# Soft mixture-of-experts tail: slot outputs per expert and eight batches, moved within SBUF to rows of expert and slot

**Trace summary.** One profiled execution on the slowest core, in us unless ns is written; L12 is line 12 of the kernel. 1 busy time (PEld: TensorE's weight loads), 2 busy tenths in 40 slices (PEclk: granted clock), 3 DMA queues, 4 the chain that ended last, 5 costly groups with the idle time before them and its releaser, 6 DMA issues. The chain is left out here.

```text
span 538.5 us, 9651 instructions
## 1 busy us (share of the span) xinstructions
PE 479.6 (89%) x3880; PEld 343.8 (64%) x3880; DVE 277.3 (51%) x579; ACT 190.5 (35%) x383; POOL 168.4 (31%) x148
## 2 busy tenths in 40 slices
PE   6689989999996999988998968969797778999997
PEld 3277765566552688776877857847585556874444
DVE  1775124454342885433134678747966784006555
ACT  0143142344332452433141034464224576324342
POOL 0002543322200343705200034325763451007773
PEclk9859999999999699997998989896999799999999
DMA  7990000445580500009327458208000401500111
GB/s 272 316 405 2 1 0 1 156 189 218 213 319 5 172 0 1 1 3 341 128 80 280 110 192 235 50 16 345 32 2 0 158 0 34 193 9 21 41 40 60
DMA packets 21741, 62.52 MB, mean 116 GB/s; under 512 B 2112, under 2 KB 3648, under 8 KB 19520
## 3 DMA queue, kind: packets, MB, share of 16 engines
q1 hardware_dynamic: 21696, 61.90, 33.2%
HBM read 50.35 MB, written 11.53 MB: 115 GB/s over the span
## 5 line engine op out<-in xcount | busy, mean ns | idle before, releaser
L1639 POOL TENSOR_TENSOR so_lo<-so,so_hi 128x512 fp32r<-128x512 f32 x28 | 35.2, 1291 | 45.8 <-ACT so_hi L1717 45.8
L1730 DVE TENSOR_TENSOR so<-bank,M 128x512 f32<-128x512 f32 x32 | 22.1, 692 | 38.7 <-PE bank L1674 35.5
L1072 POOL TENSOR_TENSOR sc<-sc,hsmax 128x512 f32<-128x512 f32 x16 | 16.7, 1043 | 77.8 <-DVE hsmax L1162 77.8
L547 PEld LDWEIGHTS bank<-ident,ctx 128*128 128x128 f32 x256 | 27.8, 141 | 8.2 <-issue 7.0
L547 PE MATMUL bank<-ident,ctx 128*128 128x128 f32 x256 | 30.1, 275 | 1.6 <-PEq L268 0.9
L606 DVE COPY ctxT<-bank 128x512 f32<-128x512 f32 x32 | 21.9, 688 | 17.5 <-PE bank L547 17.2
L1717 ACT ACTIVATE so_hi<-so 128x512 fp32r<-128x512 f32 x32 | 20.2, 633 | 30.1 <-DVE so L1730 25.5
L531 POOL TENSOR_SCALAR mask_bias<-mask 128x512 f32<-128x512 uint8 x8 | 11.9, 1490 | 59.1 <-DVE sm L612 45.2
L558 PE MATMUL bank<-ctxT,QT 128*64 128x512 f32 x128 | 29.2, 598 | 1.1 <-ACT ctxT L641 1.1
L575 PE MATMUL bank<-ctx,probT 128*64 128x512 f32 x128 | 28.9, 593 | 0.7 <-ACT probT L651 0.7
L1662 PE MATMUL bank<-SI,WR 128*128 128x256 f32 x128 | 27.9, 380 | 1.4 <-PEq L1475 1.4
(11 more groups left out here) (241 smaller groups left out, 1122.6 us busy)
## 6 DMA issues: line engine op xcount, KB each, us to landing
ctx<-in_ctx SPq DMA_DIRECT2D x16, 1024.0 KB, 7.0
scr_c2p<-qp SPq DMA_DIRECT2D x8, 576.0 KB, 7.1
scr_p2c<-qp SPq DMA_DIRECT2D x8, 576.0 KB, 6.4
c2p<-scr_c2p SPq DMA_DIRECT2D x8, 512.0 KB, 4.2
p2c<-scr_p2c SPq DMA_DIRECT2D x16, 256.0 KB, 5.3
WR<-in_w SPq DMA_DIRECT2D x1, 4096.0 KB, 15.9
X<-in_x SPq DMA_DIRECT2D x1, 2048.0 KB, 11.1
AT<-in_w SPq DMA_DIRECT2D x1, 2048.0 KB, 10.2
```

Of the source, the lines that this page charges most:

```text
L547: last = pe.transpose(turn_banks[i % 4][:, k * P:(k + 1) * P], ctx[t % 3][:, b, k, c * P:(c + 1) * P], ident[:, :])
L1072: pool.tensor_tensor(pairs, pairs, smax[t % 2][:, 8 * k:8 * k + 8].unsqueeze(2).broadcast_to([P, 8, S]), ALU.subtract).then_inc(shifted, 1)
L1639: eng.tensor_tensor(so_lo[n % NSO][:, :], so[n % NSO][:, :], so_hi[n % NSO][:, :].bitcast(F32), ALU.subtract).then_inc(ready, 1)
L1730: dve.tensor_tensor(so[n % NSO][:, :], bank[g][:, :], b2x[:, g, :], ALU.add).then_inc(so_ready, 1)
```

**Timings so far.**

| what | us |
|---|---|
| median of 3 runs | 545.5 |
| the profiled execution's own time | 540.38 |
| its span, first to last instruction | 538.5 |
| 453 to 483 us (first products): TensorE busy | 27.99 of 30 |
| 483 to 538 us (second products, combination): TensorE busy | 52.25 of 55 |
| the same stretch: VectorE, ScalarE, GpSimd busy | 30.34, 20.25, 35.19 |

**Reference program.**

```python
# x: 16 batches x 64 tokens x 512; 16 experts x 16 slots; w1 512x128 and w2 128x512 for each expert
logits = einsum('bnd,des->bnes', x_unit * scale, mu_unit)
dispatch = softmax(logits, axis=1)                                       # over the 64 tokens
combine = softmax(logits.reshape(B, N, E * S), axis=-1).reshape(B, N, E, S)   # over all 256 slots
slot_in = einsum('bnd,bnes->besd', xn, dispatch)
h = gelu(einsum('besd,edh->besh', slot_in, w1) + b1)
slot_out = einsum('besh,ehd->besd', h, w2) + b2
out = x + einsum('besd,bnes->bnd', slot_out, combine)
```

**Patch.** SI is laid out by expert, with eight batches side by side for each slot. Expert by expert, one loop does the first products, Gelu, the split of the hidden values and of w2 into high and low halves, and two groups of slot outputs (128 rows of slot and batch, half = eight batches) by three fp32r products each. w2 and its bias go through four buffers each. A DMA within SBUF moves each group of slot outputs from 128 partitions (slot and batch) to the 16 partitions of its expert's slots. When experts 0 to 7 and 8 to 15 are complete, tiles are combined by plain fp32 products without zeros, two batches in two column groups of 64. The routing loop turns two blocks of combine weights for a tile where it turned four, on GpSimd with one instruction for two, and no longer splits them. The diff, cut (POOL is GpSimd, dve VectorE, act ScalarE, pe TensorE, sp the DMA queue; `load_w2` fills `W2[:, e % NW, :]`):

```diff
-    SI = sb("SI", [P, NC, E, B, SL])
+
+    SI = sb("SI", [P, E, NC, 2, SL, 8])
...
+    NW = 4
+    W2 = sb("W2", [P, NW, D])
...
+    def load_w2(sp, e):
+        sp.dma_start(W2[:, e % NW, :], a["w2"][e]).then_inc(w2_loaded[e % NW], 16)
+
+    combT = sb("combT", [P, T, 2, P])
...
+                    pool.tensor_scalar(cn[t % 2][:, :], ce[t % 2][:, :], crec[:, t:t + 1], None, ALU.mult
+                                       ).then_inc(cn_ready, 1)
...
+                    b = 2 * t + k % 2
+                    copy(SI[:, :, c:c + 2, b // 8, :, b % 8].rearrange("p e c s -> p c e s"),
...
-                    if 1 <= t <= T:
-                        dve.wait_ge(comb_hi_ready, t)
-                        dve.tensor_tensor(combT_lo[:, t - 1, :, :], c_bank[:, :].rearrange("p (g n) -> p g n", g=EG),
-                                          combT_hi[:, t - 1, :, :].bitcast(F32), ALU.subtract).then_inc(combT_ready, 1)
...
+    so2 = [[over("so2_00", [P, 8, D], "AT", 0, F32), over("so2_01", [P, 8, D], "XN", 0, F32)],
+           [over(f"so2_1{half}", [P, 8, D], "SI", half, F32) for half in range(2)]]
+    so = [over(f"so{i}", [P, D], "LG", i, F32) for i in range(NSO)]
+    b2x = [over(f"b2x{i}", [P, D], "M2", i, F32) for i in range(NW)]
...
+            for e in range(NW):
+                load_b2(e)
+            for n in range(2 * E):
+                e, half = n // 2, n % 2
+                sp.wait_ge(so_ready, n + 1)
+                sp.dma_start(so2[e // 8][half][SL * (e % 8):SL * (e % 8 + 1), :, :], so[n % NSO][:, :]
+                             ).then_inc(so_moved[n % NSO], 16)
+                if half and e + NW < E:
+                    load_w2(sp, e + NW)
+                    load_b2(e + NW)
...
+            def hidden(e):
+                if e >= 2:
+                    pe.wait_ge(h_ready, e - 1)
                 for c in range(NC):
...
+                    last = pe.matmul(h_banks[e % 2][:, 0:B * SL], W1[:, e, c, :], SI[:, e, c, :, :, :],
                                      start=(c == 0), stop=(c == NC - 1))
                 last.then_inc(h_done, 1)
...
+
+            def slot_outputs(e):
+                pe.wait_ge(w2_hi_ready, e + 1)
+                pe.wait_ge(h_hi_ready, e + 1)
+                for half in range(2):
+                    n, cols = 2 * e + half, slice(P * half, P * half + P)
+                    dst = so_banks[n % 4][:, :]
+                    if n >= 4:
+                        pe.wait_ge(so_ready, n - 3)
+                    pe.matmul(dst, Hs_hi[e % 2][:, cols], W2_hi[:, e % NW, :], start=True, stop=False)
+                    pe.wait_ge(w2_lo_ready, e + 1)
+                    pe.matmul(dst, Hs_hi[e % 2][:, cols], W2_lo[:, e % NW, :], start=False, stop=False)
+                    pe.wait_ge(h_lo_ready, e + 1)
+                    pe.matmul(dst, Hs_lo[e % 2][:, cols], W2_hi[:, e % NW, :], start=False, stop=True
+                              ).then_inc(so_done, 1)
+
+            def combine(t, k):
+                for b in range(2):
+                    last = pe.matmul(y_banks[t][64 * b:64 * b + 64, :], combT[:, t, k, 64 * b:64 * b + 64],
+                                     so2[k][t // 4][:, 2 * (t % 4) + b, :], start=(k == 0), stop=(k == 1))
+                if k:
+                    last.then_inc(y_done, 1)
+
+            pe.wait_ge(w1_loaded, 16)
+            for e in range(E + 1):
+                if e < E:
+                    hidden(e)
+                if e:
+                    slot_outputs(e - 1)
...
+            for i in range(NSO):
+                pe.wait_ge(so_moved[i], 16 * E // NSO)
+            for t in range(4):
+                combine(t, 0)
+            for i in range(NSO):
+                pe.wait_ge(so_moved[i], 16 * 2 * E // NSO)
+            for t in range(4):
+                combine(t, 1)
+            pe.wait_ge(so_ready, 2 * E)
+            for t in range(4, T):
+                combine(t, 0)
+                combine(t, 1)
...
+            for e in range(E):
+                pool.wait_ge(w2_hi_ready, e + 1)
+                pool.tensor_tensor(W2_lo[:, e % NW, :], W2[:, e % NW, :],
+                                   W2_hi[:, e % NW, :].bitcast(F32), ALU.subtract).then_inc(w2_lo_ready, 1)
...
+                if e >= 2:
+                    act.wait_ge(h_lo_ready, e - 1)
+                act.activation(Hs[e % 2][:, :], h_banks[e % 2][:, 0:B * SL], ACT.Gelu, bias=b1c[:, e:e + 1]
                                ).then_inc(h_ready, 1)
...
+                act.wait_ge(h_ready, e + 1)
+                if e >= 2:
+                    act.wait_ge(so_done, 2 * (e - 1))
+                act.activation(Hs_hi[e % 2][:, :], Hs[e % 2][:, :], ACT.Copy).then_inc(h_hi_ready, 1)
...
+            def high_weights(e):
+                dve.wait_ge(w2_loaded[e % NW], 16 * (e // NW + 1))
+                if e >= NW:
+                    dve.wait_ge(so_done, 2 * (e - NW + 1))
+                    dve.wait_ge(w2_lo_ready, e - NW + 1)
+                dve.tensor_copy(W2_hi[:, e % NW, :], W2[:, e % NW, :]).then_inc(w2_hi_ready, 1)
+
+            for e in range(NW):
+                high_weights(e)
+            for e in range(E + 1):
+                if e < E:
+                    dve.wait_ge(h_hi_ready, e + 1)
+                    if e >= 2:
+                        dve.wait_ge(so_done, 2 * (e - 1))
+                    dve.tensor_tensor(Hs_lo[e % 2][:, :], Hs[e % 2][:, :], Hs_hi[e % 2][:, :].bitcast(F32),
+                                      ALU.subtract).then_inc(h_lo_ready, 1)
+                if e:
+                    v = e - 1
+                    dve.wait_ge(b2x_loaded[v % NW], 16 * (v // NW + 1))
+                    for n in (2 * v, 2 * v + 1):
                         dve.wait_ge(so_done, n + 1)
                         if n >= NSO:
...
+                            dve.wait_ge(so_moved[n % NSO], 16 * (n // NSO))
+                        dve.tensor_tensor(so[n % NSO][:, :], so_banks[n % 4][:, :], b2x[v % NW][:, :], ALU.add
                                           ).then_inc(so_ready, 1)
+                    if v + NW < E:
+                        high_weights(v + NW)
+            for t in range(T):
+                dve.wait_ge(y_done, t + 1)
+                dve.tensor_tensor(fin[t][:, :], y_banks[t][:, :], X[:, t, :], ALU.add).then_inc(fin_ready, 1)
```

More of the change, by code:

```diff
@@ L1429, in phase_routing_and_experts @@
                               w1_loaded, stored, out):
-    SI = sb("SI", [P, NC, E, B, SL])
+    SI = sb("SI", [P, E, NC, 2, SL, 8])
     W1 = WR[:, :, :, :].rearrange("p a c n -> p (a c n)").rearrange("p (e c n) -> p e c n", e=E, c=NC)
-    W2 = [XN[:, :, :], AT[:, :, :].rearrange("p c n -> p (c n)").rearrange("p (e n) -> p e n", e=8)]
-    w2 = a["w2"].rearrange("e h d -> h e d")
+    NW = 4
+    W2 = sb("W2", [P, NW, D])
     b1c = sb("b1c", [P, E])
-    w2_loaded = sem("w2_loaded")
+    w2_loaded = [sem(f"w2_loaded{i}") for i in range(NW)]
     b1_loaded = sem("b1_loaded")
-    b2_loaded = sem("b2_loaded")
-    combT_hi = sb("combT_hi", [P, T, EG, P], F32R)
-    combT_lo = sb("combT_lo", [P, T, EG, P], F32R)
+    def load_w2(sp, e):
+        sp.dma_start(W2[:, e % NW, :], a["w2"][e]).then_inc(w2_loaded[e % NW], 16)
+    combT = sb("combT", [P, T, 2, P])
     with ExitStack() as rt:
@@ L1444, in rb @@
             return rt.enter_context(nc.sbuf_tensor(name, shape, dt))
-        ce = [over(f"ce{u}", [P, EG, 4, SL], "M2", u, F32) for u in range(2)]
+        ce = [over(f"ce{u}", [P, ES], "M2", u, F32) for u in range(2)]
         le = [over(f"le{u}", [P, 4, S], "M2", 2 + u, F32) for u in range(2)]
-        c_bd = [over(f"c_bd{u}", [P, EG, 4, 2, SL], "M2", 2 + u, F32) for u in range(2)]
+        cn = [over(f"cn{u}", [P, ES], "M2", 4 + u, F32) for u in range(2)]
         dT = [rb(f"dT{u}", [P, ES]) for u in range(2)]
@@ L1455, in phase_routing_and_experts @@
         lt_banks, d_bank, c_bank, si_banks = bank[0:2], bank[2], bank[3], bank[4:8]
-        bd_zero = sem("r_bd_zero")
         ce_ready = sem("ce_ready")
         crec_ready = sem("crec_ready")
-        cbd_ready = sem("cbd_ready")
+        cn_ready = sem("cn_ready")
         comb_turned = sem("comb_turned")
@@ L1470, in phase_routing_and_experts @@
         dT_ready = sem("dT_ready")
-        comb_hi_ready = sem("comb_hi_ready")
         si_done = sem("si_done")
@@ L1478, in _ @@
                 sp.dma_start(b1c[:, :], a["b1c"]).then_inc(b1_loaded, 16)
-                sp.dma_start(W2[1], w2[:, 8:16, :]).then_inc(w2_loaded, 16)
+                for e in range(NW):
+                    load_w2(sp, e)
             @block.gpsimd
             def _(pool):
-                for u in range(2):
-                    pool.memset(c_bd[u][:, :, :, :, :], 0.0).then_inc(bd_zero, 1)
-                pool.wait_ge(bd_zero, 2)
                 for t in range(T):
@@ L1515, in turn_combine @@
                 def turn_combine(t):
-                    pe.wait_ge(cbd_ready, 2 * (t + 1))
+                    pe.wait_ge(cn_ready, t + 1)
```

(78 more changed lines are left out.)

**Effect.** The kernel now needs 12.6% more time.

The changed kernel takes 609.15 us (median of 4 runs, 605.65 to 612.9) where the kernel before takes 544.06 us in the same comparison (541.62 to 545.55). The ratio on record, taken from fast runs of both alone, is 1.126 with a 95% interval of 1.119 to 1.132; these two medians alone give 1.120. The profiled execution's span is 609.1 us at a mean granted TensorE clock of 0.893 of full speed, against 538.5 us at 0.946.

What follows compares the result with a forecast made beforehand. VectorE's round trips for w2 were taken to bound the expert loop: start at 450 us, 6 us to the first addition, eleven turns (81), about 28 us for the end, span near 565 us; predicted 572 us, range 550 to 597.

Steps and rivals of the forecast that it cites:

- The chain that was forecast: Expert loop: after an expert's bias additions VectorE stands twelve times for a whole round trip of the w2 load.
- the trip of a load behind the two moves: Expert loop: w2 load queued behind two output moves into only 16 partitions, taken as 5 us.
- the 28 us for the end: After the turns: the last four experts, the combination and the store, about 28 us.
- the 565 forecast: Whole profiled span: to end near 565 us instead of 538.5, about 27 us later.
- the start of the first products: Start of the expert loop: at 450 us instead of 454.5.
- A turn: Expert loop: load 5 us, w2 split 0.6, low half 0.4, two additions of 0.69; about 7.4 us where TensorE needs 3.1.
- Routing: Routing loop: VectorE loses one instruction of 0.69 us per tile; with the wait ahead of it, 5 us less in all.
- The start of the experts: From the start of the first products to the first bias addition: 6 us.
- TensorE's sum of 64 us for 77: Expert products: first ones kept, second ones 96 one-pass products (22 us), combining about 14 us; some 64 us for 77.
- The strongest way to the other side: Expert loop: load lands in 2 us even behind the moves, turn 4.4 us, span about 532 us, time 539 us.
- The row that the 2.0 us came from: DMA profile row: taken as loads of 256 KB landing in 2.0 us into an idle queue.

**Why the prediction was right in its direction and wrong in its size.**

The forecast was 572 us (550 to 597), slower; measured were 609 us. The chain that was forecast is the one that held. What failed is the price of the transfers in it: the trip of a load behind the two moves was taken at 5 us and took 6.7, and the pace of the moves after the last load, left out of the 28 us for the end, gives 15.5 of the 18 us by which the end ran over. The writes of the slot inputs SI to their new, spaced addresses had no price either. The profiled span is 609.1 us for the 565 forecast: the turns give 15 us of that, the end 18, the start of the first products 8.7 (458.7 us for 450), and the way from there to the first turn 2.2.

- **The main cause.** VectorE, after the two bias additions of an expert, next asks for w2 of four experts on, which the DMA queue loads only after that very addition; and the load lands late because it queues behind two moves within SBUF that write only 16 neighbouring partitions. VectorE waits 82.0 us in twelve such trips and TensorE follows it. The forecast rested on this chain, and it holds: asking two experts later, with every transfer left in place, took the time from 609 to 583.5 us; moves of the same size into all 128 partitions (which leaves the slot outputs in the wrong places, so it tells of time alone) took it to 560.5 us; both together to 529.3 us, 2.3% below the kernel before (1.6 to 2.9), with TensorE busy for 43.6 of 44 us of the expert loop.
- **A turn: 7.4 us said, 8.75 us measured.** VectorE's own part was about right (2.0 us from landing to the end of the second addition; 2.4 was said). The trip was taken as 5 us, near a row of loads into 64 partitions (5.3 us); it was 6.7 us: 0.6 for the issue of the second move and 6.0 to 6.6, on average 6.1, from the load's issue to its landing. Over eleven turns the sum was short by 15 us. With moves to 128 partitions the load lands in 3.0 us.
- **The end: 28 us said, 46 us measured.** I had put it together for the last four experts without the pace of the moves. With no loads left to wait for, the last eight moves follow each other at about 2.35 us, the additions wait for their buffers, and the combination stands for 10.8 us until the last move has landed. With the moves sent to all partitions and nothing else changed, the time from the last load's issue to the end fell from 45.2 to 29.7 us; with VectorE asking two experts later and nothing else changed it stayed at 45.1; with both it was 26.6 us, near the 28 forecast. So 15.5 us of these 18 are the same slow move in a second place.
- **On the path into 16 partitions** the Trainium skill, "SBUF — State Buffer", section "Door 1: The DMA port swizzle", says that partitions 0 to 15 reach 4 of 16 DMA ports, for about 109 GB/s at best. The trace agrees within 3%: 256 KB (262,144 bytes) in 2.35 us are 112 GB/s. The measured 2.35 us stands by itself, and so does what moves into every eighth partition, sixteen still but not neighbours, took: 3.8 us to landing for 6.0.
- **Routing: 5 us off said, 1.6 us on measured.** The removed subtraction did go, but the SI writes, 32 bytes apart now, went from 0.68 to 1.08 us on VectorE and from 12.8 to 23.8 us in all on ScalarE, which was then busy without a gap: 3.84 us a tile for 3.91. I had not priced the new addresses at all. With SI laid out so that neighbouring values are written again, and the first products reading in steps instead, a tile took 3.06 us and routing 32.0 us, 4.7 less than before: without the steps the 5 us would have come about. The same section of the Trainium skill says that consecutive accesses to the same 16-byte line run at full rate and that four fp32 values is how far one can step for free; a step of eight that slows the writes agrees with it.
- **The start of the experts** took 8.2 us to the first addition for 6 said, with the first 16 product instructions in 5.1 us at a granted clock of 0.72 and a table load of 1.28 us on ScalarE.
- **TensorE's sum of 64 us for 77 was not what failed.** At the full clock, which the run with both edits shows, the new expert loop is 3.12 us a turn (3.1 said) and the combination 14.2 us (14 said). In the changed kernel the granted clock was 0.75 over the turns, which cost little or nothing there, where TensorE waited anyhow, and about 2.6 us at the end (48 combining instructions in 13.2 us at a granted clock of 0.80, in 10.5 at 1.00 with both edits).
- **The strongest way to the other side**, a load landing in 2 us behind the moves, did not come near: 6.0 us. The row that the 2.0 us came from is a store of the output, not a load. In the runs the kernel came out faster than before only with both edits, when VectorE did not wait and the moves were quick.

**What to carry to other kernels.**

When a buffer is refilled in a loop, look at which engine releases the refill and which engine's next instruction waits for it; if it is the same one, every turn holds a whole round trip, and look whether the buffers let it ask later: two turns later saved 26 us here and moved no transfer. Price a DMA by the partitions that it writes as well as by its bytes, and remember that what queues behind it pays too. When a layout is turned for one reader, price both sides of it: here each order made some engine step through memory, and each step cost between 57% (a VectorE write, 687 to 1081 ns) and 90% (a ScalarE write, 595 to 1128 ns), with 60% for a TensorE read at the full clock (379 to 608 ns).

**What the runs showed that I had not expected.**

- A step costs TensorE as a reader too: fp32 products of 256 columns, read in steps of 64 bytes, took 608 ns for each instruction at the full clock, where they took 379 ns with neighbouring values. At half the clock the two orders took the same 3.6 us for eight.
- A transfer into all partitions pays for a slow one ahead of it: the w2 load went from 3.0 to 6.0 us when only the moves ahead of it were narrowed, and issuing it ahead of them bought no more than 1.5 us a turn (7.28 for 8.75), because the moves of the turn before were still there.
- With the demand moved, the moves landed later than in the changed kernel (12.0 us for 6.0) while the kernel became faster: a time to landing can say how long the queue is, and not how slow the transfer.
- What stays open: why sixteen partitions spread over all 128 still took 3.8 us where writing all took 2.4; number of partitions and size of the pieces on each were not told apart.
